# Second products of blocks 0 and 1 taken side by side, tile by tile, in a two-layer ternary MLP kernel

**Profile.** How to read it: one execution, slowest core, us unless ns; L and a number is a source line. 1 busy time by engine, 2 the same in 40 slices (tenths; PEclk the granted TensorE clock), 3 DMA queues, 4 the chain that set the end, 5 groups by cost and what they waited for, 6 DMA issues and landing times.

```text
span 1014.2 us, 15259 instructions; the slowest of 8 cores (999.2 to 1014.2 us)
## 1 busy us (share of the span) xinstructions
PE 905.7 (89%) x4144; PEld 391.2 (39%) x4144; DVE 732.4 (72%) x1263; ACT 636.2 (63%) x656; POOL 394.9 (39%) x251
## 2 busy tenths in 40 slices
PE   2888147868999999999999999999999999999997
PEld 0333012323344444444444444444444444444443
DVE  3777779998845658486869686968787877867553
ACT  1224977892686657767676767676767676766620
POOL 0222100022189899944334351616160707070600
PEclk9899578979999999999999999999999999999999
DMA  8999669263774661939283847474646466544551
GB/s 270 337 345 346 227 237 379 48 156 103 155 178 104 166 156 42 181 104 209 79 186 106 163 128 150 142 139 140 130 143 135 156 127 165 115 136 89 161 125 45
DMA packets 219882, 164.95 MB, mean 163 GB/s; under 512 B 190992, under 2 KB 190992, under 8 KB 219792
## 3 DMA queue, kind: packets, MB, share of 16 engines
q1 hardware_dynamic: 214608, 145.03, 55.2%
q0 software_dynamic: 5184, 18.88, 4.8%
HBM read 85.23 MB, written 31.46 MB: 115 GB/s over the span
## 4 chain that ended last, share of the span: by engine, by line
PE 56%; DVE 19%; DVEq 8%; issue 5%; SPq 4%; ACT 3%; DMA 2%; ACTq 2%; POOL 1%; POOLq 0%
PE pw L1734 24%; PE pw L1745 9%; PE pw L1656 7%; PE pr L1734 4%; PE pw L1610 3%; SPq L318 2%; DVE BIG L1272 2%; DVEq L1222 2%; PE pr L1610 2%; DMA BIG<-xh 2%; ACT BIG L745 2%; DVE sm L1176 2%; DVE BIG L1203 2%; DVE sm L1214 2%; PE pu L1622 1%
## 5 line engine op out<-in xcount | busy, mean ns | idle before, releaser
L1734 PE MATMUL pw<-BIG 128*128 128x512 fp8e4 x1152 | 264.7, 379 | 0.4 <-issue 0.2
L1745 PE MATMUL pw<-BIG 128*128 128x512 fp8e4 x1152 | 256.2, 379 | 7.9 <-DVE BIG L1272 7.9
L1745 PEld LDWEIGHTS pw<-BIG 128*128 128x128 f16 x1152 | 109.9, 98 | 151.1 <-issue 24.5
L1734 PEld LDWEIGHTS pw<-BIG 128*128 128x128 f16 x1152 | 110.2, 98 | 138.4 <-issue 11.1
L1214 DVE TENSOR_REDUCE sm<-BIG 128x1 f32<-128x1024 f32 x124 | 147.6, 1212 | 10.6 <-ACT BIG L792 6.7
L971 ACT COPY BIG<-pw 128x512 f32<-128x512 f32 x144 | 83.7, 581 | 86.9 <-PE pw L1734 86.9
L922 ACT ACTIVATE BIG<-BIG,sm 128x4096 f16<-128x4096 f32 x27 | 102.4, 3793 | 45.0 <-DVE sm L1235 45.0
L975 ACT ACTIVATE BIG<-BIG,sm 128x512 f32<-128x512 f32 x144 | 102.2, 720 | 32.4 <-DVE BIG L1415 32.2
L1656 PE MATMUL pw<-BIG 128*128 128x512 fp8e4 x448 | 102.9, 389 | 13.6 <-DVE BIG L1296 7.6
L538 POOL TENSOR_TENSOR sm<-sm 128x1 f32<-128x1 f32 x31 | 23.2, 747 | 232.8 <-DVE sm L1168 232.8
L927 ACT ACTIVATE BIG<-BIG,sm 128x4096 f16<-128x4096 f16 (+1 forms) x27 | 100.1, 3708 | 2.6 <-ACT BIG L922 0.4
(11 more groups left out here) (156 smaller groups left out, 1318.4 us busy)
## 6 DMA issues: line engine op xcount, KB each, us to landing
BIG<-w2t SPq DMA_DIRECT2D x9, 2048.0 KB, 9.8
out<-BIG POOLq DMA_DIRECT2D x36, 512.0 KB, 4.1
BIG<-xh SPq DMA_DIRECT2D x33, 512.0 KB, 19.1
BIG<-w1t SPq DMA_DIRECT2D x32, 512.0 KB, 15.3
BIG<-xo SPq DMA_DIRECT2D x31, 512.0 KB, 5.2
BIG<-out SPq DMA_DIRECT2D x29, 512.0 KB, 4.7
out<-BIG SPq DMA_DIRECT2D x22, 512.0 KB, 3.5
BIG<-BIG SPq DMA_TRANSPOSE x100, 4.3
```

The source lines that it names most:

```text
L1734: m = t.matmul(bank, a[:, k, :], w[:, k, :], start=start and k == 0, stop=k == 3, skip_group_check=not start)
L1745: m = t.matmul(bank_, a[:, n, :], w(n), start=start and n == 0, stop=n == 15, skip_group_check=not start)
```

**Timings so far.**

| | before |
|---|---|
| median time | 1020.14 us (1018.69 us the fastest of 3) |
| span of the profiled execution (slowest core, core 1) | 1014.2 us |
| spans of the 8 cores | 999.2 to 1014.2 us |
| TensorE matmuls busy | 905.7 us (89%) |
| VectorE busy | 732.4 us (72%) |
| ScalarE busy | 636.2 us (63%) |
| GpSimd busy | 394.9 us (39%) |
| mean granted TensorE clock, cores 0 to 7 | 0.990, 0.960, 0.986, 0.959, 0.991, 0.959, 0.986, 0.962 |

**Reference program.**

```python
# layer norm, input product, a linear recurrence over the tokens, output product, residual
u = einsum('bld,nd->bln', layernorm(x), W_in)          # N = 64, D = 1024
h = h * Abar + u_t * Bbar                              # scan over L = 8192 tokens
x = x + einsum('bln,dn->bld', h * C, W_out)
# layer norm, then a feed-forward layer with 8-bit activations and ternary weights
quant_act(x)    = clip(round(x * s), -128, 127) / s,  s = 127 / max|x| over the row
quant_weight(w) = clip(round(w / m), -1, 1) * m,      m = mean|w| over the whole matrix
h = gelu(quant_act(layernorm(x)) @ quant_weight(w1).T) # 4096 wide
x = x + quant_act(h) @ quant_weight(w2).T
```

**Change tried.** On TensorE, `mm2(0)` and `mm2(1)` become one loop over the 8 tiles of w2: with each tile, block 1 is multiplied into the second pair of banks (`pout2`) and then block 0 into the first (`pout`). `mmu(3)` and `mmy(3)` stand before tiles 6 and 7. `mm2(2)` follows directly, cut around `mmu(4)` and `mmy(4)`, and no longer stands between `mm1(4)` and `mm1(5)`. On VectorE, the four maxima and the scale of block 2 stand among the ternary tiles, and its rounding right behind `scan(3)`; `fin(1)` and `fin(0)` come after `requant_a(3)` and `requant_c(3)`, and `stats(4)` behind `fin(0)`. `mm2(2)` waits for both `fin`s. On ScalarE `xnorm(4)` stands after `k1round(3)`; the transposes of block 2 (`tk2(2)`) and `tk1(3)` are issued ahead of `txn(4)`.

```diff
--- before.py
+++ after.py
@@ -382,7 +382,7 @@
                         sp.dma_start_transpose(out=k2Te[1][:, 16 * i:16 * i + 16, :],
                                                in_=k2b1[i]).then_inc(S["hT1"], 16)
                     return
-                elif c < PAIR0 + 2:
+                elif 3 <= c < PAIR0 + 2:
                     sp.wait_ge(S["mm2"], c - 1)
                 if c < PAIR0:
                     sp.dma_start_transpose(out=k2T_of(c), in_=k2b_of(c)).then_inc(S[f"hT{c % 2}"], 16)
@@ -443,8 +443,9 @@
             txn(3)
             load(5)
             load(6)
+            tk2(2)
+            tk1(3)
             txn(4)
-            tk1(3)
             txn(5)
             tk1(4)
             load(7)
@@ -452,8 +453,6 @@
                 if b == 4:
                     tk2(3)
                 txn(b + 3)
-                if b == 3:
-                    tk2(2)
                 tk1(b + 2)
                 if b + 5 < PAIR0 + 4:
                     load(b + 5)
@@ -540,7 +539,7 @@
             def store(c):
                 p = (c - PAIR0) // 2 + 1
                 if c < PAIR0:
-                    g.wait_ge(S["out"], c + 1)
+                    g.wait_ge(S["out"], max(2, c + 1))
                 elif c % 2:
                     g.wait_ge(S["v2"], p)
                     g.wait_ge(S["v3"], p)
@@ -645,8 +644,8 @@
             g.wait_ge(S["thr2"], 1)
             g.tensor_tensor(s1(98), tu, nhalf, ALU.pow)
             inv1(3)
+            front(3)
             inv1(4)
-            front(3)
             store(0)
             inv1(5)
             front(4)
@@ -932,9 +931,9 @@
                 k2int(c)
 
             hbf(3)
-            xnorm(4)
             center(3)
             k1round(3)
+            xnorm(4)
             hbf(4)
             xnorm(5)
             center(4)
@@ -1255,8 +1254,8 @@
                 D_().then_inc(S["k2v" if c == 2 else "k2"], 1)
 
             def fin(c):
-                v.wait_ge(S["mm2"], c + 1)
-                po = pout if c < PAIR0 - 3 or c % 2 else pout2
+                v.wait_ge(S["mm2"], 2 - c if c < 2 else c + 1)
+                po = pout2 if c == 1 or c >= PAIR0 - 3 and c % 2 == 0 else pout
                 if c >= 2:
                     v.wait_ge(S[f"rl{c % 2}"], 16 * (c // 2))
                 v.scalar_tensor_tensor(xg[c % 2], po, a2_of(c), xg[c % 2],
@@ -1374,24 +1373,27 @@
                 ternary(2, w, t2g)
                 if i == 2:
                     stats(3)
-            fin(0)
+                    hmax(2, 0)
+                elif i == 4:
+                    hmax(2, 1)
+                elif i == 5:
+                    hmax(2, 2)
+                    hmax(2, 3)
+                elif i == 6:
+                    hscale(2)
             scan(3)
-            stats(4)
-            hmax(2, 0)
+            hquant(2)
             addy(3)
             requant_a(3)
-            hmax(2, 1)
+            fin(1)
             requant_b(3)
             requant_c(3)
-            hmax(2, 2)
-            hmax(2, 3)
-            hscale(2)
+            fin(0)
+            stats(4)
             stats(5)
             scan(4)
-            hquant(2)
             addy(4)
             requant_a(4)
-            fin(1)
             requant_b(4)
             requant_c(4)
 
@@ -1649,8 +1651,6 @@
                         if c == PAIR0 - 3:
                             t.wait_ge(S["gelu"], 8 * PAIR0)
                 for n in range(lo, hi):
-                    if c == 0 and n % 4 == 0:
-                        t.wait_ge(S["q2"], n // 4 + 1)
                     w = ORDER2[n // 4]
                     for d in range(2):
                         i = t.matmul(po[:, d * 512:(d + 1) * 512], k2T_of(c)[:, 4 * w + n % 4, :],
@@ -1712,21 +1712,41 @@
             mm1(1, 3, 8)
             mm1(2)
             total(2)
-            mm2(0)
+
+            def second_of_0_and_1(i):
+                if i == 0:
+                    t.wait_ge(S["hT0"], hT_count(0))
+                    t.wait_ge(S["hT1"], hT_count(1))
+                    t.wait_ge(S["gelu"], 24)
+                t.wait_ge(S["q2"], i + 1)
+                w = ORDER2[i]
+                for c, po in ((1, pout2), (0, pout)):
+                    for n in range(4 * i, 4 * i + 4):
+                        for d in range(2):
+                            m = t.matmul(po[:, d * 512:(d + 1) * 512], k2Te[c][:, 4 * w + n % 4, :],
+                                         t2T[w][:, n % 4, d * 512:(d + 1) * 512],
+                                         start=(n == 0), stop=(n == 31))
+                    if i == 7:
+                        m.then_inc(S["mm2"], 1)
+
+            for i in range(6):
+                second_of_0_and_1(i)
             mmu(3)
-            mm2(1, 0, 4)
+            second_of_0_and_1(6)
             mmy(3)
-            mm2(1, 4, 28)
+            second_of_0_and_1(7)
+            mm2(2, 0, 8)
             mmu(4)
-            mm2(1, 28, 32)
+            mm2(2, 8, 24)
             mmy(4)
+            mm2(2, 24, 32)
             for b in range(3, PAIR0):
                 mm1(b, 0, 2)
                 mmu(b + 2)
                 mm1(b, 2, 4)
                 mmy(b + 2)
                 mm1(b, 4, 8)
-                if b >= 4:
+                if b >= 5:
                     mm2(b - 2)
 
             def prod(bank, a, w, start, sem):
```

**After the run.** Run time went up by 1.2%.

The changed kernel takes 1030.93 us (median), against 1019.63 us for the kernel before (its median with one more run than in the table ahead): a ratio of 1.0125, 95% interval 1.0101 to 1.0148, so 11.3 us slower and clearly so.

What follows compares the result with a forecast made beforehand. The odd cores set the end, with TensorE hardly idle from 285 us, so earlier gains or losses stay. Losses of 3 + 3 us, less about 2, were summed as 4 us: 1024 us, range 1015 to 1032.

Steps and rivals of the forecast that it cites:

- this second cost: Block 5's first product, right behind block 4's: TensorE outruns ScalarE and stalls, 3 us net of small waits that vanish.
- About 2 us off for overlap and a warmer TensorE: In the sum of both losses: about 2 us subtracted because work overlaps and TensorE runs warmer.
- The first cost: Block 3's first product starts at 268 us instead of 265 (251 plus the moved 13.98 us product): a loss of 3 us.
- The strongest way to the other side: Block 2's product starts near 244 us, block 4's statistics are not missed, filled tile waits count fully, ScalarE keeps up: 1014 us.

**Why the prediction was wrong.**

The forecast was 1024 us, 4 us slower, with a range of 1015 to 1032 us. The kernel takes 1030.93 us against 1019.63, 11.3 us slower. The direction was right, both costs that it named are there, and the range held the time; the likely case was less than half of what was lost.

**Main cause of the measured outcome.** The change takes block 2's second product (64 matmuls, 13.82 us of TensorE) out from between the first products of blocks 4 and 5. Under it ScalarE did block 3's second rounding (3.69 us) and block 4's first (3.79 us), with a wait of 3.29 us for VectorE ahead of them. ScalarE kept its pace: it served block 5's first group 17.88 us after the end of block 4's first product, before and after. Without the product in between TensorE runs into it: block 5's first product takes 27.96 us instead of 15.12. Shown both ways: with that move alone, in an otherwise unchanged kernel, the time was 1030.18 us against 1019.84 (ratio 1.0114) and the product 28.00 us; with the product put back and all the rest of the change kept, 1024.64 us (ratio 1.0060) and 15.13 us. Counted from the end of block 2's first product, the stage of the later blocks starts at 156.92 to 156.95 us before on the four odd cores, which set the time, at 168.93 to 170.23 us with the change, at 168.90 to 170.09 us with the move alone and at 162.96 to 163.18 us with the product put back.

**The step that failed: the size of this second cost.** The prediction named the mechanism, that TensorE outruns ScalarE once this product no longer stands between the two, but put it at 3 us "net of small waits that vanish". It measured 12.84 us in block 5's first product less 3.88 us given back in the first products of blocks 3 and 4, 9.0 us net, on core 1. The rounding of 3.81 us that it counted under the product had ended 4.4 us before the product began (277.32 + 3.81 us against 285.50); the one under it was block 4's. Two more things were missing. First, there was a second wait in the same product: besides 4.36 us for a gelu, 4.32 us for block 7's transposed input, which is issued behind block 3's long transpose (4.85 us on the issuing queue), which itself waits for ScalarE's rounding. Second, behind both waits TensorE ran at its lower clock (3.57 and 3.23 us for groups that take 1.89), and 3.81 us went into that.

**"About 2 us off for overlap and a warmer TensorE": nothing came off, and on balance TensorE was colder.** The granted clock from the end of block 2's first product to block 3's was 0.85 after and 0.90 before, and in block 5's first product 0.76 after and 1.00 before. In the first of these stretches TensorE was busy 15.58 us longer for a product of 13.82 us, so 1.76 us more went into slow matmuls. Only in the first products of blocks 3 and 4 was TensorE warmer, 1.00 against 0.95, which is 1.78 us of the 3.88 given back. The two costs measured in the full change add up to the loss, 4.35 + 8.96 = 13.31 us, with nothing to take off.

**The first cost, the later start of block 3's first product, was put at 3 us and measured 4.35 us.** Its milestones were good. Shifted by the 4.37 us that this execution was late anyway, the last ternary tile ended at 235.2 us (forecast 235.8), the second `fin` at 247.9 (248.3), block 4's small input product started at 256.0 (256) and block 3's first product at 269.1 (268). The interleaved product did fill the waits between tiles: from its first matmul to its last, 31.6 us, TensorE never idled. What it missed is that the interleaved loop needs block 1's transposed output at its first tile: TensorE waited 8.55 us ahead of it for a transpose, where it had waited 6.38 us for the tile. That cost no time, as the product still ended at 246.1 us, before VectorE reached the first `fin` (247.20 us). The 1.76 us of slow matmuls are enough for the 1.35 us above the forecast.

**The strongest way to the other side**, an early block 2 product and a ScalarE that keeps up, at 1014 us, did not come: block 2's second product started 46.7 us after the end of its first (252.46 - 205.73; the way to 1014 us needed about 42.6) behind a wait of 6.33 us for the second `fin`, and ScalarE did not keep up.

**The parts don't add.** The move alone put the stage of the later blocks 12.04 us later, the rest alone 6.10 us, both together 13.31 us. In the full change the moved product fills most of an idle that the rest opens (14.33 us with the product put back, two waits of 6.33 and 1.96 us with it moved), so it does good where it went; it is missed more where it left.

**Behind ScalarE stands the next limit.** With seven eighths of the second roundings of blocks 3 and 4 left out, the gelu wait fell from 4.36 to 1.38 us, but block 5's first product still took 26.74 us. In that trace ScalarE waits 4.57 us for GpSimd, which works out the row factor of block 8's normalisation only behind five instructions of 3.8 us each on the weights of the later blocks. With the roundings cut and the transpose of block 7's input issued ahead of block 3's long one, ScalarE waits 4.08 us for the same, and the product takes 26.74 us again, though TensorE's granted clock was 0.81 against 0.87. What stays open is how much of the 12.84 us would be left without GpSimd's place in the chain: no run moved those instructions, and GpSimd's part is read from the traces alone.

**What to carry to other kernels.**

A long product that needs nothing new is cover for the engines behind it. Before it is moved to fill one gap, list what ScalarE, VectorE, GpSimd and the transpose queue did under it and add that up against the TensorE work that is left on either side; here 13.8 us of cover filled an idle elsewhere and cost 12.84 us at its old place. A stall is priced as its wait plus the matmuls behind it that run at the lower clock, and if one wait is cut, look for what waits next before counting the gain.

**What the runs showed of the hardware.**

TensorE's granted clock made a stretch with less waiting slower. With the transpose of block 7's input issued sooner, the waits in block 5's first product fell from 9.08 to 8.67 us on core 7, but they came as three (4.36, 1.68 and 2.63 us) close behind each other instead of two long ones and a short one (4.36, 4.31 and 0.41 us); the clock over the product was 0.67 instead of 0.76, and it took 30.70 us instead of 27.96. Core 1 shows the same (30.68 against 27.96 us); on cores 3 and 5 the product grew by 1.08 and 1.35 us, and the waits in all by 0.2 and 0.1 us. Groups of 8 matmuls took 3.57 us where they take 1.89 us at full clock, so this is the lower of the two levels, 1.2 GHz against 2.4 GHz. The Trainium skill (TensorE: Matmul & The Clock Gate, The HAM clock gate) gives this gate two states, idle at 1.2 GHz and busy at 2.4 GHz, and the trace agrees, with 3.57 against 1.89 us. It also says there that the ramp costs "<1% of a typical kernel span". The trace does not agree: busy time and granted clock over the whole trace, taken in stretches of 0.5 us, give about 24 us lost at the lower clock, an estimate, which is 2% of the 1033.7 us. The 3.81 us of block 5's product alone are 0.4% of it, and yet a third of the 11.3 us that the change lost.

ScalarE did not go round a blocked instruction: with the change, the gelu that began at 309.60 us had its input when TensorE ended that group at about 302.6 us. Until 304.94 us ScalarE stood idle, since the instruction ahead of that gelu waited for VectorE, and then it did this one and a rounding, both of other blocks, first. The Trainium skill (TensorE: Matmul & The Clock Gate, Architectural detail) has the queues of ScalarE and VectorE as strict first in, first out; by those 7 us the trace agrees.
